# Graph convolution with layer norm: product turns of blocks 1 and 2 taken by rows

## The diff under test

`TURNS` lists the order of the turns of each block. Blocks 1 and 2 now go row by row, both halves of a row one after the other, as block 0 does; block 3 still goes by halves. In stage 2 the chunks of block 2 are set anew between the turns of block 1: three chunks stand behind two turns (before: behind one), the next three behind six (before: behind four), and the last behind all eight (before: behind four).

```diff
-    TURNS = [[(r, m) for r in range(S) for m in range(2)] if I == 0 else [(r, m) for m in range(2) for r in range(S)]
+    TURNS = [[(r, m) for r in range(S) for m in range(2)] if I < S - 1 else [(r, m) for m in range(2) for r in range(S)]
              for I in range(S)]
...
-        [("turn", 1), ("chunk", 3), ("turn", 3), ("chunk", 4), ("turn", 4)],
+        [("turn", 2), ("chunk", 3), ("turn", 4), ("chunk", 3), ("turn", 2), ("chunk", 1)],
         [("chunk", 3), ("turn", 8)],
```

## What the kernel has to compute

```python
Ws = 0.5 * (W + jnp.swapaxes(W, -1, -2))
A = jax.nn.sigmoid(U @ U.T)
K = Ws * A[None, :, :]
deg = jnp.maximum(K.sum(axis=-1), EPS)
d = jax.lax.rsqrt(deg)
K = K * d[:, :, None] * d[:, None, :]
y = w_scale * jnp.einsum('bnm,bmc->bnc', K, x)
out = _layernorm(x + y, axis=-1)
```

## The kernel as it stood

| | |
|---|---|
| time, median of 3 runs | 470.17 us (467.11 to 473.38) |
| span of the profiled execution | 468.1 us |
| VectorE (DVE) busy | 401.2 us, 86% |
| TensorE (PE) busy | 387.9 us, 83% |
| ScalarE (ACT) busy | 262.7 us, 56% |
| DMA queue q1, share of 16 engines | 81.4% |
| DMA queue's loads of K waiting for TensorE's turns | 18.8 us, 50 times |
| VectorE waiting for ScalarE's root of the degrees | 14.2 us, 10 times |

### One profiled run, no edit

The page is one execution under the profiler, slowest core; times in us unless marked ns, Lnnn a source line. Parts: engine busy times, 40 slices in busy tenths (PEclk is TensorE's granted clock), DMA queues, the critical chain, the costliest instruction groups (busy, mean ns, idle before and its releaser), DMA issues.

```text
span 468.1 us, 7545 instructions
## 1 busy us (share of the span) xinstructions
PE 387.9 (83%) x2128; PEld 192.5 (41%) x2128; DVE 401.2 (86%) x1158; ACT 262.7 (56%) x1027; POOL 0.7 (0%) x6
## 2 busy tenths in 40 slices
PE   3945986998798997988888997988888997988980
PEld 1943532554334542443434542553334542443420
DVE  1798799899998999989998989898998999986264
ACT  2956531553638636674648635674648636674733
POOL 0000000000000000000000000000000000000000
PEclk9999899999899999998999998999999999999995
DMA  7999899997998899999999899998999899981011
GB/s 267 412 400 396 318 351 404 350 379 255 409 397 339 293 389 406 348 356 321 368 381 336 315 402 366 356 376 324 398 374 341 304 402 407 341 318 47 0 46 45
DMA packets 58071, 152.54 MB, mean 326 GB/s; under 512 B 6576, under 2 KB 12720, under 8 KB 57904
## 3 DMA queue, kind: packets, MB, share of 16 engines
q1 hardware_dynamic: 55728, 144.20, 81.4%
q10 hardware_dynamic: 2304, 7.87, 4.9%
HBM read 147.85 MB, written 4.19 MB: 325 GB/s over the span
## 4 chain that ended last, share of the span: by engine, by line
DVE 45%; PE 24%; DMA 19%; issue 5%; ACT 4%; SPq 1%; ACTq 0%; DVEq 0%
DMA L<-in_adj_t_dram 19%; DVE K L301 17%; DVE K L308 16%; PE acc L252 14%; PE psM L239 9%; DVE xz L353 5%; ACT low L459 2%; DVE xz L358 2%; DVE xs L345 1%; PE psY L262 1%; ACT psY L476 1%; DVE nwt L317 1%; DVE inv L314 1%; ACT psY L502 1%; DVE deg L333 1%
## 5 line engine op out<-in xcount | busy, mean ns | idle before, releaser
L252 PE MATMUL acc<-K,xs 128*64 128x512 f32 x640 | 186.0, 609 | 11.4 <-issue 9.8
L301 DVE TENSOR_TENSOR K<-K,L 128x1024 f32<-128x1024 f32 (+4 forms) x192 | 174.2, 908 | 21.0 <-DMA L<-in_adj_t_dram 20.3
L308 DVE SCALAR_TENSOR_TENSOR K<-K,A 128x1024 f32<-128x1024 f32 (+4 forms) x192 | 173.3, 906 | 0.0
L459 ACT ACTIVATE low<-psM 128x512 f32<-128x512 f32 x192 | 112.9, 596 | 67.0 <-PE psM L239 64.3
L252 PE MATMUL acc<-low,xs 128*64 128x512 f32 x384 | 126.1, 625 | 26.4 <-DVE xs L345 26.4
L239 PE MATMUL psM<-ident,K 128*128 128x128 f32 x960 | 125.3, 280 | 20.9 <-DVE K L308 19.4
L239 PEld LDWEIGHTS psM<-ident,K 128*128 128x128 f32 x960 | 105.1, 142 | 84.7 <-DVE K L308 47.1
L459 ACT ACTIVATE K<-psM 128x128 f32<-128x128 f32 (+2 forms) x96 | 35.8, 381 | 94.0 <-PE psM L239 93.8
L252 PEld LDWEIGHTS acc<-K,xs 128*64 128x64 f32 x640 | 48.3, 138 | 71.4 <-issue 69.0
L252 PEld LDWEIGHTS acc<-low,xs 128*64 128x64 f32 x384 | 32.5, 141 | 87.8 <-issue 52.8
L488 ACT ACTIVATE xz<-xz,shift,rstd 128x64 f32<-128x64 f32 x96 | 41.6, 433 | 0.0
(11 more groups left out here) (40 smaller groups left out, 141.7 us busy)
## 6 DMA issues: line engine op xcount, KB each, us to landing
K<-in_adj_dram SPq DMA_DIRECT2D x40, 448.0 KB, 6.0
L<-in_adj_t_dram SPq DMA_DIRECT2D x40, 448.0 KB, 5.9
K<-in_adj_dram SPq DMA_DIRECT2D x32, 512.0 KB, 5.9
L<-in_adj_t_dram SPq DMA_DIRECT2D x32, 512.0 KB, 4.5
K<-in_adj_dram SPq DMA_DIRECT2D x40, 384.0 KB, 5.7
L<-in_adj_t_dram SPq DMA_DIRECT2D x40, 384.0 KB, 5.7
K<-in_adj_dram SPq DMA_DIRECT2D x40, 320.0 KB, 6.3
L<-in_adj_t_dram SPq DMA_DIRECT2D x40, 320.0 KB, 5.9
```

The costliest lines, as they stand in the source:

```text
L252: last = nc.tensor.matmul(acc[h * C:(h + 1) * C, m * SQ:(m + 1) * SQ], xs[:, I * S + r, :], moving(I, 2 * m + h, r), start=(I == 0 and r = ...
L301: nc.vector.tensor_tensor(row_piece(p), row_piece(p), ring_piece(b * NP + p), ALU.add).then_inc(sum_done, 1)
L308: nc.vector.scalar_tensor_tensor(row_piece(p), row_piece(p), 1.0, a_piece(p), ALU.mult, ALU.mult, accum_out=part[:, t, k:k + 1]).then_inc( ...
L459: nc.scalar.activation(to, psM[:, g % S, 0:n * P], ACT.Copy, accum_out=part[:, J * S + c, 2 + I:3 + I]).then_inc(k_low, 1)
```

## On the chip

New time over old: 1.0074, so slower.

The kernel after the change took 474.11 us against 471.06 us before, medians of 20 runs each. The ratio is 1.0074, with a 95% interval of 1.0048 to 1.0100: about 3.5 us slower (0.0074 x 471.06), between 2.3 and 4.7 us. The predicted time was 475 us.

A forecast was written before the change was run, and what follows sets the result against it. VectorE, busy 86% of the span, was taken to set the pace, with the DMA queue waiting for its sums. 470.2 us plus 6.1 of waits for the root minus 1.5 from loads gave about 475 us, range 469 to 480.

The forecast's parts named there:

- The mechanism: Block 2: ScalarE takes the root behind six turns instead of four, and VectorE's reciprocal, in mid-stream, waits for it.
- The delay of the root: Block 2's root on ScalarE: two more turns ahead of it make it 1.83 us later, as four take 3.65 us.
- The waits: VectorE at block 2's reciprocal, batches 0 to 6: the delay's excess over each batch's slack, 6.1 us in all.
- What the loads give back: VectorE's 20.3 us of waits for transposed pieces: stalls let loads catch up, taking 1 to 2 us off.
- The last batch: Block 2 of the last batch: TensorE sets the end, scaled x is still ready before block 2's turns; costs nothing.
- No gain from earlier release of rows: K loads for the next batch: the queue waits for TensorE only at block 0's rows, not blocks 1 and 2's; no gain.
- The strongest way to the other side: Stalls fall into VectorE's load waits and next loads run more evenly, saving more than is added: 467 us; no chance given.

## Afterwards

### Why the prediction was right

**Main cause.** The kernel lost 0.74% (0.48 to 1.00%) because block 2's root, which ScalarE takes in the order of its queue behind the mirror of chunk (3, 1), came to stand behind six turns of TensorE instead of four. That made the chain from block 1's to block 2's reciprocal 11.26 us long instead of 9.55, more than the roughly 10 us that VectorE needs there, and VectorE idled for the rest. With the root alone moved ahead of those mirrors, and the new turns and chunks left as they are, the ratio to before was 0.9995 (0.9961 to 1.0029). With two more turns put ahead of it the chain was 12.98 us and the kernel took 485.94 us.

**The mechanism** was forecast as it is: VectorE waits at block 2's reciprocal. The kernel before shows no such wait in a batch with another behind it; the kernel after shows one in batches 2 to 6.

**The delay of the root** was put at 1.83 us, two turns out of a row in which four took 3.65 us. It is 1.71 us, by the last batch (9.55 to 11.26) and by the run with two turns more (11.26 to 12.98). Halving the row was a little too much: in the profiles two turns by themselves (eight records) take 1.94 us and four take 3.65, so two more turns add 1.71 us.

**The waits** were put at 6.1 us over seven batches, as delay less slack. Measured: 1.17, 1.66, 1.05, 0.81 and 1.19 us in batches 2 to 6, 5.88 in all. That the sum came so near is in part luck. Batches 4 and 5 had been put at 0.52 and 0.49 us and cost twice that or nearly, batch 0 had been put at 0.76 us and shows 0.09 us of idle time, and batches 2 and 6, put at 1.38 us each, cost 1.17 and 1.19. The slack read before the change is no fixed quantity, as part of it was VectorE's own waiting for loads: in batches 4 and 5 this fell from 1.15 and 1.27 us in the stretch to 0.41 and 0.66.

**What the loads give back** was put at 1.5 us. In the stretch concerned VectorE's waits for loads fell from 6.54 to 3.54 us over batches 1 to 6, by 3.0 us, and this is the greater part of why 5.88 us of new waits lengthened the stretches by only 3.24 us. Batch 3 shows it whole: before, 0.35 and 1.40 us of waits for loads and 11.46 us in all; after, 1.66 us for the root and 11.26 us in all. In that stretch the term was right in kind and put at half its size. Over the span the waits for loads are 20.3 us in both kernels, so the argument as it stood, that this total would shrink, did not come true: they shrank where the root's wait took their place and grew elsewhere, mostly where a stretch has its fixed length anyway (15.63 us from block 3's to block 0's reciprocal, with or without a wait for loads in it).

**The last batch** was put at nothing, since TensorE was said to set its end. This step was wrong. From block 1's reciprocal there to the end it is 43.13 us before and 43.60 us after, 0.47 us more. What is later there doesn't wait for TensorE's turns but in ScalarE's queue, in which the copy of the first half of the product stands behind the store of the batch before. ScalarE's timeline, before and after the change:

```profile
449.93 0.35 ACTq L518 DMA_DIRECT2D out_dram<-xz  x1
450.37 0.59 ACT L466 COPY yT<-acc 128x512 f32<-128x512 f32 x1 [5.09 <-PE acc L252]
```

```profile
452.21 0.35 ACTq L518 DMA_DIRECT2D out_dram<-xz  x1
452.66 0.59 ACT L466 COPY yT<-acc 128x512 f32<-128x512 f32 x1 [5.09 <-DVE xz L358]
```

The copy follows the store by 0.44 and 0.45 us. The turns that it reads had ended by 449.22 and 451.04 us, more than 1.1 us earlier; the releaser that the second row names is the end of a later turn. The store waits for VectorE's normalising of the batch before, this for ScalarE's squares, and those stand in ScalarE's queue behind the mirrors of blocks 2 and 3. With chunk (3, 3) of block 2 behind all eight turns, its mirror comes right ahead of block 3's, which begin 0.48 us later after block 1's reciprocal than before. The squares, the end of the normalising, the copy and the end all come 0.46 or 0.47 us later by the same measure, and from the copy on it is 17.69 us in both kernels. With two chunks behind all eight turns it is 43.75 us from that reciprocal to the end with turns by rows and 43.73 us by halves, 0.6 us more than before.

**What the time was made of.** The forecast rise was 4.6 us, the measured one 3.5 us (2.3 to 4.7). That 475 and 474.11 us lie so near is helped by the starting point, 470.17 us in the first three runs and 471.06 us over twenty.

**No gain from earlier release of rows** was right as an outcome: VectorE's waits for loads stayed at 20.3 us. The reason given, that the DMA queue waits for TensorE at loads of block 0 and not at those of blocks 1 and 2, was not. The 18.8 us of such waits on the list stand for the greater part at loads of block 1 (11.3 us), and they are no real waits: the turn that a load of K needs had ended at least 1.0 us before the queue came to it, 3.5 us for rows of block 1. Rows that nothing waited for were freed earlier, by some 7 us in block 1. The strongest way to the other side, loads running more evenly, did not show.

The Trainium skill says in "PSUM — Partial Sum Buffer", section "Engine vs sequencer instructions", that the queues of ScalarE, VectorE and GpSimd are strictly first in, first out. The trace agrees: the root waits behind mirrors that it doesn't need, and starts 2.15 us ahead of its reader where it stands ahead of them.

**What stays open.** With the chain short but chunks (3, 2) and (3, 3) behind all eight turns, the kernel still took 0.50% more than before (0.13 to 0.87%), by rows and by halves alike, some 2.4 us. The 0.6 us of the last batch are shown; the rest is not. In single profiles slow stretches of TensorE's clock (17.27 us instead of 15.63 from block 3's to the next block 0's reciprocal) filled the gap, but three of them stand in a second profile of the unchanged kernel as well. The mean granted clock of the runs behind these ratios doesn't settle it: by rows it was 0.969, as in the kernel before beside it, and by halves 0.967 against 0.973. The change has one chunk behind all eight turns, and its early-root version is level with before, so this matters little for the result.

### What to carry to other kernels

Before moving work on one engine, look for small operations on another that stand in its queue behind what is moved, and write down the length of the chain from the last fixed point to the reader: in this kernel it cost nothing up to the reader's own pace, and where it was the longest path in every batch, each 1.71 us more of it cost 1.71 us a batch. A stretch that takes the same time in every iteration, whatever else is waited for in it, is the sign of such a chain laid bare. A wait that a profile lists is to be checked against what the instruction needs: the loads' 18.8 us were not waits for their own turns. Place a short operation of this kind right behind its real input, not behind work that merely comes before it in the program.

### What the runs showed of the hardware

TensorE's granted clock fell to half for some microseconds in many batches, and where such a dip fell decided what it cost. These are windows of a second profile of the kernel before, 470.75 us (window, us, busy us and instructions of PE, PEld, DVE, ACT and POOL, granted clock, DMA share, GB/s). TensorE had sat idle for 1.96 us, waiting for VectorE's K, up to 290.55 us:

```profile
290.00:292.00 2.00, 1.46 (x8) 1.13 (x10) 1.97 (x6) 0.93 (x5) 0.00 (x0) 0.72 1.03 405
292.00:293.50 1.50, 1.50 (x4) 0.28 (x4) 1.47 (x5) 0.44 (x2) 0.00 (x0) 0.50 1.04 401
293.50:295.00 1.50, 1.50 (x7) 0.38 (x4) 1.50 (x5) 0.00 (x0) 0.00 (x0) 0.74 1.03 394
295.00:297.00 2.00, 2.00 (x16) 1.49 (x17) 1.97 (x6) 1.45 (x5) 0.00 (x0) 1.00 1.04 397
```

A clock of 0.50 is the lower level, 1.2 GHz, and 1.00 is 2.4 GHz. The dip lengthened the stretch from block 3's to the next block 0's reciprocal from 15.63 to 17.27 us. A dip in the turns of block 2, right behind TensorE's wait for scaled x, left the stretch at 15.64 us in batch 3 of the same profile, though sixteen records took 5.35 us there and not 3.65. Not every such gap was followed by one: in the kernel after, in batch 6, TensorE waited 1.96 us at the same place and the same eight records took 1.94 us.

The Trainium skill tells of this gate in "TensorE: Matmul & The Clock Gate", Part 1: it passes half of the pulses, 1.2 GHz, when the engine has been idle. The level agrees with the 0.50 of the window above.
